# Heads' output as one bf16 product of six terms instead of an fp32 product

### Which function is being tuned?

```python
Z = einsum('bhqk,bhkd->bhqd', softmax(masked scores), V)
out = einsum('bhsd,de->bse', Z, WO) + 16 * bO      # WO is 16 x 256
x = x + attention(xn) + feed_forward(xn)            # b2 is the feed-forward's last bias
```

### Which lines change?

The sum `z` of a chunk is split on GpSimd into three bf16 parts, laid out as 108 columns (six terms of 18 values), and turned by a bf16 identity for all four token tiles at once. WO with both biases is split once, and its parts are copied by DMA into 108 rows. "out" is then one bf16 product per tile and 32 tokens. The turned tile that ScalarE evicts grows from 128 x 128 to 108 x 512. Forecast gets a new job "parts", other costs for "sum" and "out", 0.005 us more for every product, and other values of two thresholds, so the whole order is laid out anew. At the start of the attention stage TensorE waits for the bf16 identity instead of for the setting of `zs`.

```diff
+OUT_TERMS = [(0, 0), (0, 1), (0, 2), (1, 0), (1, 1), (2, 0)]
+ROWS = DH + 2
+OUT_ROWS = len(OUT_TERMS) * ROWS
+ALIKE = [sum(a == part for a, _ in OUT_TERMS) for part in range(PARTS)]
...
+    PRODUCT = 0.005
...
-    SCORES_AHEAD = 0.25
+    SCORES_AHEAD = 0.2
     MAXIMA_AHEAD = 0.3
-    MAXIMA_PULL = 0.02
+    MAXIMA_PULL = 0.01
...
             if n >= QB and s == SUM_STEP and h == 0:
-                self.rest.append((("sum", n - QB), 0.0))
+                self.parts(n - QB)
...
-            self.pe = start + {"z": 0.46, "sum": 0.25, "out": 0.86}[job[0]]
+            self.pe = start + {"z": 0.46, "sum": 0.25, "out": 0.23}[job[0]]
...
+    def parts(self, m):
+        self.order.append(("parts", m))
+        self.pool = max(self.pool, self.pe) + 2.0
+        self.rest.append((("sum", m), self.pool))
...
+                def sum_in_parts(m):
+
+                    b, c = divmod(m, CB)
+                    z = zs[b % 2][:, TT * c:TT * (c + 1), 0:ROWS]
...
+                    nc.gpsimd.tensor_scalar(block(0), z.unsqueeze(2).broadcast_to([P, TT, ALIKE[0], ROWS]), 1.0, 0.0, ALU.mult, ALU.add).then_inc(p_step, 1)
...
+                    nc.gpsimd.tensor_tensor(zl[:], z, zp[:, :, 0:ROWS], ALU.subtract).then_inc(p_step, 1)
...
+                    nc.gpsimd.tensor_scalar(block(1), zl[:].unsqueeze(2).broadcast_to([P, TT, ALIKE[1], ROWS]), 1.0, 0.0, ALU.mult, ALU.add).then_inc(p_step, 1)
...
+                    nc.gpsimd.tensor_tensor(zp[:, :, ends[2]:ends[3]], zl[:], zp[:, :, ends[1]:ends[1] + ROWS], ALU.subtract).then_inc(p_step, 1)
...
-                    nc.scalar.activation(zT[:], sc[i % 3][:, 0:P], ACT.Copy).then_inc(sc_done, 1)
+                    nc.scalar.activation(zT[0:OUT_ROWS], sc[i % 3][0:OUT_ROWS], ACT.Copy).then_inc(sc_done, 1)
...
                     for t in range(TT):
-                        ins = pe.matmul(to[COLS * t:COLS * (t + 1), 0:P], zs[b % 2][:, TT * c + t], ident[:], start=True, stop=True)
+                        for r in range(0, OUT_ROWS, COLS):
+                            r1 = min(r + COLS, OUT_ROWS)
+                            ins = pe.matmul(to[r:r1, t * P:(t + 1) * P], zp[:, t, r:r1], identb[:], start=True, stop=True)
...
-                            ins = pe.matmul(to[r:r + COLS, D * t:D * (t + 1)], zT[:, r:r + COLS], wo[:, 2 * half + t], start=True, stop=True)
+                            at = (2 * half + t) * P + r
+                            ins = pe.matmul(to[r:r + COLS, D * t:D * (t + 1)], zT[0:OUT_ROWS, at:at + COLS], wo[0:OUT_ROWS], start=True, stop=True)
...
                 pe.wait_ge(pv_cleared, 1)
-                pe.wait_ge(zs_set, 4)
+                pe.wait_ge(ident_cast, 1)
```

More of the change, by code:

```diff
@@ L104 @@
 SUM_STEP = 5
+WO_SPLIT = ("S", 1, 4, 0)
+WO_PLACE = ("S", 1, 8, 0)
 QKD = 16 * 2 * len(TERMS)
@@ L231, in lay @@
             w = width(*STEPS[s])
-            self.pe = start + w * self.COLUMN
+            self.pe = start + w * self.COLUMN + self.PRODUCT
             begin = max(self.act, self.pe + self.LATE)
@@ L246, in lay @@
             self.order.append(("V", n, s, piece))
-            self.pe = start + self.columns(s, piece) * self.COLUMN
+            self.pe = start + self.columns(s, piece) * self.COLUMN + self.PRODUCT
             if piece == PIECES - 1 and s + 1 in FIRST:
@@ L258, in lay @@
             self.order.append(job)
-            self.pe = start + sum(piece[3] for piece in MAXIMA[job[2]]) * self.COLUMN
+            self.pe = start + sum(piece[3] for piece in MAXIMA[job[2]]) * self.COLUMN + 2 * self.PRODUCT
             self.dve = max(self.dve, self.pe + self.LATE) + self.reading(job[2])
@@ L272, in lay @@
                 self.bank.append(self.act + 0.1)
+                self.pool = max(self.pool, self.act + 0.15) + 1.9
                 self.landed[job[1:]] = self.act + 8.0
@@ L280, in lay @@
                 if job[1] == QUADS - 1:
-                    self.rest.append((("sum", CB * (B - 1) + job[2]), self.pool))
+                    self.parts(CB * (B - 1) + job[2])
                 return
-            self.pe = start + {"z": 0.46, "sum": 0.25, "out": 0.86}[job[0]]
+            self.pe = start + {"z": 0.46, "sum": 0.25, "out": 0.23}[job[0]]
             begin = max(self.act, self.pe + self.LATE)
-            self.act = begin + {"z": 0.3, "sum": 0.16, "out": 0.49}[job[0]]
+            self.act = begin + {"z": 0.3, "sum": 0.49, "out": 0.49}[job[0]]
             self.bank.append(self.act + 0.11)
@@ L929, in attend @@
         zs = [sb(f"zs{v}", [P, KT, COLS]) for v in range(2)]
-        zT = sb("zT", [P, P])
-        wo = sb("wo", [P, TT, D])
+        zp = sb("zp", [P, TT, OUT_ROWS], BF16)
+        zl = sb("zl", [P, TT, ROWS])
+        zT = sb("zT", [P, CH], BF16)
+        identb = sb("identb", [P, P], BF16)
+        w_in = sb("w_in", [ROWS, D])
+        wp = sb("wp", [ROWS, PARTS, D], BF16)
+        wo = sb("wo", [P, D], BF16)
         fs = [sb(f"fs{v}", [P, 2, D]) for v in range(2)]
@@ L940, in attend @@
         ones_landed = [shared["ones_landed0"]] + [sem(f"ones_landed{u}") for u in range(1, 3)]
-        wo_cleared = sem("wo_cleared")
         wo_loaded = sem("wo_loaded")
+        wo_step = sem("wo_step")
+        wo_placed = sem("wo_placed")
+        ident_cast = sem("ident_cast")
+        p_step = sem("p_step")
         zs_cleared = sem("zs_cleared")
@@ L981, in store_out, with load_wo, place_wo @@
                     sp.dma_start(out[b, c * CH:(c + 1) * CH, :].rearrange("(t p) d -> p t d", p=P), y[m % 4][:]).then_inc(out_stored[m % 4], 16)
+                def load_wo():
+                    sp.dma_start(w_in[0:DH], WO).then_inc(wo_loaded, 16)
+                    sp.dma_start(w_in[DH:DH + 1], bO.rearrange("(a n) -> a n", a=1)).then_inc(wo_loaded, 16)
+                    sp.dma_start(w_in[DH + 1:DH + 2], b2.rearrange("(a n) -> a n", a=1)).then_inc(wo_loaded, 16)
+                def place_wo():
+                    sp.wait_ge(wo_step, 4)
+                    for i, (_, part) in enumerate(OUT_TERMS):
+                        sp.dma_start(wo[ROWS * i:ROWS * (i + 1)], wp[:, part]).then_inc(wo_placed, 16)
                 def loads(n, s):
@@ L1000, in _ @@
                     put_ones(sp, shared["ones"], ks[u], ones_landed[u])
[L1001 to L1007, removed]
+                load_wo()
                 for v in range(2):
@@ L1012, in _ @@
                         loads(job[1], job[2])
+                    if job == WO_PLACE:
+                        place_wo()
                     if job[0] == "S" and job[2:] == (0, 0) and job[1] >= QB:
@@ L1065, in add_heads @@
                         if b >= 2:
-                            pool.wait_ge(sc_ready, SC["sum", CB * (b - 2) + c] + 1)
+                            pool.wait_ge(p_step, 4 * (CB * (b - 2) + c + 1))
                         nc.gpsimd.tensor_scalar(to, z1[:], 1.0, 0.0, ALU.mult, ALU.add).then_inc(z_added, 1)
@@ L1069, in add_heads, with split_wo @@
                         nc.gpsimd.tensor_tensor(to, z1[:], to, ALU.add).then_inc(z_added, 1)
+                def sum_in_parts(m):
+                    b, c = divmod(m, CB)
+                    z = zs[b % 2][:, TT * c:TT * (c + 1), 0:ROWS]
+                    ends = [ROWS * sum(ALIKE[:part]) for part in range(PARTS + 1)]
+                    block = lambda part: zp[:, :, ends[part]:ends[part + 1]].rearrange("p t (a n) -> p t a n", n=ROWS)
+                    pool.wait_ge(z_added, CB * (QB * b + QB - 1) + c + 1)
+                    if m >= 1:
+                        pool.wait_ge(sc_ready, SC["sum", m - 1] + 1)
+                    nc.gpsimd.tensor_scalar(block(0), z.unsqueeze(2).broadcast_to([P, TT, ALIKE[0], ROWS]), 1.0, 0.0, ALU.mult, ALU.add).then_inc(p_step, 1)
+                    pool.wait_ge(p_step, 4 * m + 1)
+                    nc.gpsimd.tensor_tensor(zl[:], z, zp[:, :, 0:ROWS], ALU.subtract).then_inc(p_step, 1)
+                    pool.wait_ge(p_step, 4 * m + 2)
+                    nc.gpsimd.tensor_scalar(block(1), zl[:].unsqueeze(2).broadcast_to([P, TT, ALIKE[1], ROWS]), 1.0, 0.0, ALU.mult, ALU.add).then_inc(p_step, 1)
+                    pool.wait_ge(p_step, 4 * m + 3)
+                    nc.gpsimd.tensor_tensor(zp[:, :, ends[2]:ends[3]], zl[:], zp[:, :, ends[1]:ends[1] + ROWS], ALU.subtract).then_inc(p_step, 1)
+                def split_wo():
+                    pool.wait_ge(wo_loaded, 16 * 3)
+                    nc.gpsimd.tensor_scalar(wp[:, 0], w_in[:], 1.0, 0.0, ALU.mult, ALU.add).then_inc(wo_step, 1)
+                    pool.wait_ge(wo_step, 1)
+                    nc.gpsimd.tensor_tensor(w_in[:], w_in[:], wp[:, 0], ALU.subtract).then_inc(wo_step, 1)
+                    pool.wait_ge(wo_step, 2)
+                    nc.gpsimd.tensor_scalar(wp[:, 1], w_in[:], 1.0, 0.0, ALU.mult, ALU.add).then_inc(wo_step, 1)
+                    pool.wait_ge(wo_step, 3)
+                    nc.gpsimd.tensor_tensor(wp[:, 2], w_in[:], wp[:, 1], ALU.subtract).then_inc(wo_step, 1)
                 def add_out(m, half):
@@ L1075, in add_out @@
```

(19 more changed lines are left out.)

### What does the profiler show before the change?

The page is one execution under the profiler, slowest core; times in us unless marked ns, Lnnn a source line. Parts: engine busy times, 40 slices in busy tenths (PEclk is TensorE's granted clock), DMA queues, the critical chain, the costliest instruction groups (busy, mean ns, idle before and its releaser), DMA issues.

```text
span 2207.4 us, 81367 instructions
## 1 busy us (share of the span) xinstructions
PE 2113.6 (96%) x35837; PEld 1395.5 (63%) x35837; DVE 1650.6 (75%) x3244; ACT 1571.0 (71%) x3107; POOL 482.2 (22%) x1073
## 2 busy tenths in 40 slices
PE   4899999999988999999999999999999999999997
PEld 4787878787655455656656556565666656566553
DVE  5435325243557989999999999999999999999950
ACT  3434343434116788888888888888888888888887
POOL 2010111111002122221313313132221313223142
PEclk9999999999999999999999999999999999999999
DMA  6443465332115112121222222122221222221020
GB/s 190 125 135 125 135 123 175 106 106 77 59 51 91 43 37 48 37 48 39 65 53 51 62 42 67 38 66 53 51 63 41 63 57 51 57 47 43 4 80 21
DMA packets 99938, 155.87 MB, mean 71 GB/s; under 512 B 13176, under 2 KB 79936, under 8 KB 99584
## 3 DMA queue, kind: packets, MB, share of 16 engines
q1 hardware_dynamic: 96896, 149.74, 26.1%
q10 hardware_dynamic: 2688, 0.92, 0.2%
HBM read 98.78 MB, written 51.71 MB: 68 GB/s over the span
## 4 chain that ended last, share of the span: by engine, by line
PE 66%; ACT 2%; issue 1%; DVE 1%; POOL 0%; POOLq 0%; ACTq 0%
PE sc L1162 21%; PE pv L1190 21%; PE ring L311 20%; ACT pr L1101 2%; PE sc L1209 2%; PE sc L1227 1%; DVE ring L324 0%; PE sc L1199 0%; ACT zt L1108 0%; DVE mx L322 0%; PE sc L1218 0%; POOL pr L1035 0%; POOLq L966 0%; POOL yo L1075 0%; DVE mx L324 0%
## 5 line engine op out<-in xcount | busy, mean ns | idle before, releaser
L1101 ACT ACTIVATE pr<-sc 128x512 f32<-128x512 f32 (+3 forms) x2560 | 1256.9, 536 | 198.4 <-PE sc L1162 162.0
L324 DVE CUSTOM_DVE_ANT_0 ring<-ring,mask 128x640 f32<-128x640 f32 (+2 forms) x976 | 866.8, 911 | 80.6 <-PE ring L311 60.5
L1162 PE MATMUL sc<-qs,ks 99*32 99x512 bf16 (+3 forms) x10240 | 888.3, 349 | 7.5 <-issue 3.7
L311 PE MATMUL ring<-ks,qs 96*32 96x512 bf16 (+3 forms) x10576 | 720.5, 336 | 10.9 <-POOL zs L1083 3.9
L1190 PE MATMUL pv<-pr,vq 128*17 128x256 f32 (+1 forms) x9216 | 694.1, 368 | 2.8 <-POOL pr L1035 1.2
L322 DVE TENSOR_REDUCE mx<-ring 128x1 f32<-128x768 f32 (+3 forms) x496 | 475.7, 959 | 32.6 <-PE ring L311 21.0
L1162 PEld LDWEIGHTS sc<-qs,ks 99*32 99x32 bf16 x10240 | 311.0, 95 | 245.0 <-ACT pr L1101 44.7
L311 PEld LDWEIGHTS ring<-ks,qs 96*32 96x32 bf16 x10576 | 311.3, 97 | 210.0 <-DVE mx L324 14.5
L1035 POOL TENSOR_SCALAR_AFFINE_SELECT pr<-pr 128x256 f32<-128x256 f32 x512 | 205.9, 408 | 940.7 <-ACT pr L1101 939.9
L1190 PEld LDWEIGHTS pv<-pr,vq 128*17 128x17 f32 x9216 | 277.6, 98 | 132.7 <-POOL pr L1035 9.4
L748 PE MATMUL psVY<-eff,g 128*128 128x256 f32 x1024 | 226.7, 382 | 0.0
(11 more groups left out here) (93 smaller groups left out, 1471.4 us busy)
## 6 DMA issues: line engine op xcount, KB each, us to landing
qk_scr<-parts SPq DMA_DIRECT2D x64, 384.0 KB, 3.2
qs<-qk_scr SPq DMA_DIRECT2D x96, 256.0 KB, 4.0
ks<-qk_scr SPq DMA_DIRECT2D x96, 256.0 KB, 4.1
v_scr<-vp SPq DMA_DIRECT2D x64, 136.0 KB, 2.8
vq<-v_scr SPq DMA_DIRECT2D x16, 544.0 KB, 3.8
x_in<-in_x SPq DMA_DIRECT2D x16, 512.0 KB, 4.1
y<-in_x SPq DMA_DIRECT2D x16, 512.0 KB, 4.6
y_scr<-y SPq DMA_DIRECT2D x16, 512.0 KB, 2.9
```

The lines of the kernel that those rows point to most:

```text
L311: ins = pe.matmul(pair[r:r + COLS, at + k1:at + k1 + w], q[0:KROWS, h, t * P + r:t * P + r + COLS], k[0:KROWS, h, k0 + k1:k0 + k1 + w], st ...
L324: ins = nc.vector.tensor_tensor_reduce(out=piece, in0=piece, in1=mask[:, MW - keys:MW], scale=1.0, scalar=NEG, op0=ALU.add, op1=ALU.max, a ...
L1101: nc.scalar.activation(pr[h // 2][probs(n, s)][:, h % 2, q0:], sc[i % 3][:, q0:], ACT.Exp).then_inc(sc_done, 1)
L1162: ins = pe.matmul(to[r:r + COLS, q0:], k[:, h, j * P + r:j * P + r + COLS], q[:, h, c * CH + q0:(c + 1) * CH], start=True, stop=True)
```

### What were the times without the change?

| | before |
|---|---|
| median of 3 executions (lowest, highest) | 2214.26 us (2209.11, 2215.43) |
| the profiled execution's own time | 2209.37 us |
| its span in the profile | 2207.4 us |
| busy PE, DVE, ACT, POOL | 2113.6, 1650.6, 1571.0, 482.2 us |
| chain that ended last: PE's share | 66% |
| PE's idle time ahead of the maxima products (L311) that POOL's setting of zs (L1083) ended | 3.9 us |

### What was predicted before the run?

The prediction took TensorE to bound mid-attention. From 2214 us it took 16 for the product and 2 for the start, and added 2 for waits on VectorE: 2198 us, 8 times in 10 between 2185 and 2211.

### Did it help?

The kernel now needs 1.3% less time.

| | before | after |
|---|---|---|
| median (lowest, highest), 4 executions each | 2211.69 us (2207.64, 2215.43) | 2184.60 us (2180.47, 2185.87) |
| ratio after to before, 95% interval (the two medians alone give 0.9878) | | 0.9871 (0.9848, 0.9894) |
| the profiled execution's own time, its span | 2209.37, 2207.4 us | 2185.87, 2183.8 us |
| busy PE, DVE, ACT, POOL | 2113.6, 1650.6, 1571.0, 482.2 us | 2088.0, 1636.2, 1570.7, 505.5 us |

What follows compares the result with a forecast made beforehand.

Steps and rivals of the forecast that it cites:

- TensorE bounds mid-attention, and its time goes to the end: Mid-attention: TensorE is busy 398.55 of 400 us; time taken off it moves the end until VectorE's 7% slack is used.
- 1.3 us a chunk, in twelve chunks: Output of twelve chunks in mid-attention: the bf16 product takes about 1.3 us each off TensorE, 16 us in all.
- The new order at zero: Whole order of work, laid out anew: priced at zero, with several us of uncertainty.
- The last four chunks at nothing: After VectorE's maxima end: larger eviction costs about 0.3 us, about repaid by ScalarE's 0.25 us wait; nothing to gain.
- the very last chunk: End of kernel: four short GpSimd operations come in, most of 3.35 us goes; within 1 us either way.
- 2 us off for waits on VectorE: Attention: a little of the gain taken off for waits on VectorE, 2 us in the sum.
- 2 us from an earlier start of attention: Start of attention: TensorE no longer waits for the setting of zs; up to 3 us gained, 2 in the sum.
- The other side, masks delayed by the splitting on GpSimd: GpSimd's splitting (about 2 us) ahead of a diagonal mask delays value products; in twelve chunks, 2222 us; slower over 0.3%: 0.06.

### Why was the prediction wrong in size?

The forecast was 2198 us, 16 us below the 2214 us of before (the median of three executions), with a range of 2185 to 2211; the kernel ran in 2184.60 us against 2211.69, 27.1 us faster. The main cause is the one that was forecast: the output's product holds TensorE for 0.44 instead of 1.72 us a chunk. The order of work, put at nothing, was the larger part of what the forecast missed. A group below is one of the 16 passes of 40 steps, counted from 1; from group 5 on, each holds one chunk's output, and group 16 holds four.

- **TensorE bounds mid-attention, and its time goes to the end: right.** With every output product of the changed kernel issued four times, in the same order, a group went from 93.23 to 94.48 us: of 1.31 us more on TensorE, 1.25 us reached the end. From the end of group 4 on, that kernel is 19.6 us slower than the changed one (13.6 in groups 5 to 15, 4.2 in group 16, 1.8 behind it), while the change gained 23.4 us over the same stretch. By the medians 20 of the 27 us come back.
- **1.3 us a chunk, in twelve chunks: right.** The output went from 2 x 0.86 to 0.44 us of TensorE, and the turning stayed near 0.2 us. Eleven of the twelve chunks lie in groups 5 to 15, where the product is worth the 13.6 us; the twelfth comes at the start of group 16, while TensorE is still busy throughout, and adds about 1.25 us by the same rate (an estimate from the 1.25 us above). That makes 14.9 of the 16 us.
- **The new order at zero: the step that failed most.** It was put at nothing either way, with several us of uncertainty. The kernel before with the three new scheduling constants alone ran in 2199.61 us against 2212.93. Groups 3 and 4, which hold no output, show the order by itself: they took 190.44 us before, 185.96 with those constants alone and 185.97 in the change, 4.5 us less. Groups 5 to 15 gained 20.2 us in the change, of which the product explains 13.6, so some 6.5 are left for the order. A busy share of 398.55 of 400 us was read as no room left; but gaps of 0.2 to 0.3 us between products lie under the tail of the matmul before and count as busy. The Trainium skill, "Perfetto Trace Analysis", section "Identifying the Most-Contended Engine", warns that TensorE's busy share is not a good measure of how close a kernel is to the roofline, and gives as the reason that pipelined matmuls look smaller in the trace. Here the share hid gaps: the same matmuls fitted into 0.67 us less a group, of which only 0.12 us had shown as idle.
- **The last four chunks at nothing: failed too.** Group 16 fell from 87.57 to 83.84 us, 3.7 us; without the twelfth chunk's share some 2.5 us of that are new. The forecast set 0.3 us of larger eviction against one wait of 0.25 us for the first half of an output. But ScalarE waited for both halves of every output in that group, 2.2 us in eight waits, and the changed kernel's list shows none of these. Only the very last chunk was near the forecast: 14.0 to 14.5 us.
- **2 us off for waits on VectorE: not there.** VectorE is busy for 374.90 of 400 us after the change, and still 1.25 of the product's 1.31 us reached the end.
- **2 us from an earlier start of attention: not shown.** TensorE's first product there came at 656.61 instead of 657.78 us, but the end of group 2 came 4.3 us later than before in the profiled execution. With the output products issued four times, which changes nothing before group 5, the end of group 2 came at 869.30 us, where it was 869.59 before and 873.85 in the change. So the start varies by more than this term from one execution to the next.
- **The other side, masks delayed by the splitting on GpSimd: did not happen.** From 1000 us to the end of group 15 no value product of the changed kernel shows a wait for a mask; from there to the end three weight loads wait 1.6 us for one, and three waited 2.5 us before. And even in the kernel before, shortening the mask from 0.41 to 0.21 us ended such waits in mid-attention and brought 0.11 us a group.

The forecast's 16 us were 16 for the product, 2 for the start and 2 taken off for VectorE. The profiled spans differ by 23.6 us: 14.9 for the product in twelve chunks, 6.5 left for the order in groups 5 to 15, 4.5 for it in groups 3 and 4, 2.5 in the rest of group 16, 0.5 lost behind it and 4.3 lost before the end of group 2. What stays open is which number of the model brings the order's share from group 5 on. The new constants alone gain 7.5 us in groups 5 to 15; but the changed kernel with the old constants still gains 18.5 us there, of the 20.2 with all of it. So the constants are enough for a better order and not needed for one, and the shares depend on each other.

### What carries over to other kernels?

Where one in-order engine bounds a long stretch, price an instruction there from start to next start, and multiply by every occurrence, also in the stretch where another engine seems to bound: it waits for these products too. A busy share near 100% on TensorE does not mean that no time is lost between products; compare the starts with the columns before calling a new order neutral. To separate a cost from the order that a planner lays around it, hold the order still and put the cost back.

### What did the runs show that was not expected?

- A weight load's wait in the list need not be time lost: 0.55 us a group of waits for the mask were worth 0.11 us when they were taken away.
- With the old constants an output cost a group next to nothing, and without it the group was no shorter: group 4, without one, took 94.93 us before, and groups 6 to 15 took 95.07. With the new constants and the same fp32 product, group 4 took 93.18 us and the later ones 94.40. So what a product costs depends on the order around it.
- The start of attention varies from execution to execution: two kernels with the same program up to the first output (the changed one, and the one with the products issued four times) ended group 2 at 873.85 and 869.30 us, and then took 185.97 and 185.93 us for groups 3 and 4. So orders are better compared by stretches behind group 2 than by whole executions, which differ by up to 8 us for one kernel (2207.64 to 2215.43 us before).
